# A four-layer graph network on one core: normalisation stage moved into the nucleus program, final layers in batches of four tiles

**Profile.** One profiled execution on the slowest core, in us unless ns is written; L12 is line 12 of the kernel. 1 busy time (PEld: TensorE's weight loads), 2 busy tenths in 40 slices (PEclk: granted clock), 3 DMA queues, 4 the chain that ended last, 5 costly groups with the idle time before them and its releaser, 6 DMA issues. The chain is left out here.

```text
span 3577.2 us, 40346 instructions
## 1 busy us (share of the span) xinstructions
PE 3187.1 (89%) x14944; PEld 1373.3 (38%) x15000; DVE 2657.6 (74%) x3718; ACT 2104.2 (59%) x2265; POOL 543.4 (15%) x274
## 2 busy tenths in 40 slices
PE   7799989887799999886999998869999998899978
PEld 3222222353344444433444444424444443222226
DVE  4699999676999999859999999363333324488854
ACT  2577777446899999438989996132111112477743
POOL 1267766240000000000000000020000000011100
PEclk9899999896899999998999999979999999999989
DMA  6100000212111111132111111120011105000011
GB/s 159 38 36 23 35 35 23 77 56 57 21 32 31 30 30 30 33 109 65 30 36 36 42 47 35 44 106 30 35 44 44 44 33 118 25 25 23 23 65 47
DMA packets 120341, 165.80 MB, mean 46 GB/s; under 512 B 38713, under 2 KB 72377, under 8 KB 115065
## 3 DMA queue, kind: packets, MB, share of 16 engines
q1 hardware_dynamic: 82576, 138.91, 11.3%
q0 software_dynamic: 37632, 25.17, 4.8%
HBM read 158.36 MB, written 30.87 MB: 53 GB/s over the span
## 5 line engine op out<-in xcount | busy, mean ns | idle before, releaser
L204 PE MATMUL banks<-arena 128*128 128x512 f32 (+5 forms) x3024 | 950.8, 467 | 51.7 <-DVE arena L1985 13.6
L650 PE MATMUL banks<-arena 128*32 128x512 f32 x7168 | 810.1, 599 | 64.6 <-DVE arena L529 45.1
L204 PEld LDWEIGHTS banks<-arena 128*128 128x128 f32 (+3 forms) x3024 | 455.8, 175 | 497.9 <-issue 433.8
L1336 DVE SCALAR_TENSOR_TENSOR arena<-arena 128x2048 bf16<-128x2048 f32 x272 | 641.7, 2359 | 1.1
L1473 ACT ACTIVATE arena<-arena 128x2048 uint8<-128x2048 f32 x240 | 480.1, 2000 | 141.8 <-DVE arena L1354 84.7
L1478 ACT ACTIVATE arena<-arena 128x2048 int8<-128x2048 f32 x240 | 478.7, 1994 | 0.0
L1176 PE MATMUL banks<-arena 128*128 128x512 f32 x1024 | 447.5, 595 | 14.8 <-ACT arena L1493 14.8
L650 PEld LDWEIGHTS banks<-arena 128*32 128x32 f32 x7168 | 206.8, 110 | 634.2 <-issue 385.9
L394 ACT ACTIVATE banks<-arena 128x1024 f32<-128x1024 f32 x330 | 369.1, 1119 | 123.9 <-DVE arena L529 120.3
L1127 PE MATMUL banks<-arena 128*128 128x512 bf16 (+1 forms) x1248 | 415.4, 484 | 2.9 <-issue 1.2
L529 DVE SCALAR_TENSOR_TENSOR arena<-banks,arena 128x1024 f32<-128x1024 f32 x330 | 387.9, 1217 | 12.9 <-PE banks L650 0.8
(11 more groups left out here) (172 smaller groups left out, 2655.3 us busy)
## 6 DMA issues: line engine op xcount, KB each, us to landing
arena<-adjT POOLq DMA_DIRECT2D x48, 512.0 KB, 14.3
arena<-c SPq DMA_DIRECT2D x24, 1024.0 KB, 4.6
arena<-adjT SPq DMA_DIRECT2D x16, 1024.0 KB, 6.3
arena<-adj SPq DMA_DIRECT2D x16, 1024.0 KB, 5.0
arena<-x SPq DMA_DIRECT2D x11, 1024.0 KB, 13.5
x<-arena SPq DMA_DIRECT2D x32, 256.0 KB, 2.0
y<-arena SPq DMA_DIRECT2D x32, 256.0 KB, 3.6
arena<-y SPq DMA_DIRECT2D x17, 256.0 KB, 2.6
```

Of the source, the lines that this page charges most:

```text
L204: last = nc.tensor.matmul(out, lhsT, rhs, start=(n == 0), stop=(n == len(pairs) - 1))
L650: last = nc.tensor.matmul(sums(par, b)[i * Q:(i + 1) * Q, :], Vs[:, par, jt, b * Q:(b + 1) * Q], tile_[:, i * BANK:(i + 1) * BANK], start= ...
L1336: return own.put(nc.vector.scalar_tensor_tensor(masked[:, :], Es[u][:, :], tables[u][:, PLUS, h:h + 1], Es[u][:, :], ALU.is_gt, ALU.mult, ...
```

**Old kernel.**

| what | value |
| --- | --- |
| median of 3 executions | 3580.5 us (3578.45 to 3581.01) |
| the profiled execution: time / span | 3579.06 us / 3577.2 us |
| TensorE products busy | 3187.1 us (89%) |
| VectorE busy | 2657.6 us (74%) |
| ScalarE busy | 2104.2 us (59%) |
| GpSimd busy | 543.4 us (15%) |
| mean granted clock of TensorE | 0.957 of full |

**Computes.**

```python
# layer 0: graph attention, 16 heads, + W_out, elu
# layer 1: "nucleus" steps (twice), then a layernorm with gamma and beta
for s in range(2):
    A = top_p_softmax((Xa @ W1) @ W2 @ (Xa @ W3).T, p=0.9)   # 2048 x 2048
    Xf = R @ Xf                                              # R: row-normalised S + I
    Xa = A @ Xa
    Z = Z + (Xf @ U1s[s] + Xa @ U2s[s])
Y = X + Z
layer1 = layernorm(Y) * gamma + beta
# layer 2: dot attention with the adjacency as mask
q, k, v = h @ Wq.T + bq, h @ Wk.T + bk, h @ Wv.T + bv
z = (q @ k.T) / sqrt(512) * adj;  z = where(z == 0, -10000, z)
layer2 = relu(softmax(z) @ v)
# layer 3: graph attention, 8 heads, elu, then four dense layers
out = relu(enc @ W1.T + b1)     # 512 -> 256
out = relu(out @ W2.T + b2)     # 256 -> 128
out = relu(out @ W3.T + b3)     # 128 -> 256
layer3 = out @ W4.T + b4        # 256 -> 512
```

**Patch.** The stage ahead of the dot attention becomes a class, `DotFront`, whose instruction streams are appended to those of the nucleus program. Its buffers lie where the nucleus program's have become free; one exponent buffer, one R-result buffer and the flag buffers give their place, so two R-result buffers remain instead of three, and the results are taken up two rounds behind instead of three. Within a round the transposes of the results come after six of the sixteen R products instead of ahead of them, and ScalarE moves them one pass later. The order of the last rounds is changed too. The values' and queries' products are as they were, and so are the norms, but for two normalised buffers instead of four, and one product buffer instead of two. The final layers load their weights and half of x during the heads of the graph attention, and take four tiles at a time: the first three layers' products are 512 columns wide instead of 128. Bias and first ELU work of later tiles is done ahead.

```diff
-def graph_attention(core, m, tag, heads, x_dram, adjT, w_dram, a1_dram, a2_dram, c_dram, degree):
+def graph_attention(core, m, tag, heads, x_dram, adjT, w_dram, a1_dram, a2_dram, c_dram, degree, load_next=None):
...
+            if load_next:
+                sp.wait_ge(v_ready, H)
+                load_next(sp)
...
# nucleus_steps
-    xfs = [core.take(D), core.take(D), core.take(D, m.w + 2 * KD * W2N + N)]
+    xfs = [core.take(D), core.take(D)]
...
+    front = DotFront(core, m, dead, y_drams[1], x_dram, gamma_dram, beta_dram, fold_dram[KD, :, :], bv_dram)
...
-    BEHIND = 3
-    xf_tile = lambda g: xfs[g % 3][:, :]
+    BEHIND = 2
+    xf_tile = lambda g: xfs[g % 2][:, :]
...
# sync engine, second step
+                if g == 2 * T - 1:
+                    sp.wait_ge(acc_ready, 2 * len(acc_at))
+                    sp.wait_ge(taken, 2 * T)
+                    front.load_y(sp, 0)
+                    front.load_rows(sp)
+                    front.load_x(sp, 0)
...
+                if g == 2 * T - 1:
+                    front.load_y(sp, 1)
+                    front.load_y(sp, 2)
                 if g == 2 * T:
                     sp.wait_ge(r_done, 2 * T)
                     sp.dma_start(Wv[:, :, :], wv_dram).then_inc(next_in, 16)
                     sp.dma_start(M[:, :, :], fold_dram[0:KD, :, :].rearrange("k p d -> p k d")).then_inc(next_in, 16)
+                    sp.wait_ge(m_done, 2 * T)
+                    for c in range(1, QUARTERS):
+                        front.load_x(sp, c)
             sp.wait_ge(y_stored, 16 * 2 * T)
-            sp.wait_ge(next_in, 32)
+            front.load_y(sp, QUARTERS - 1)
...
# TensorE, one round
+                r_product(g, 0, 6)
                 if i >= BEHIND:
                     post_turn(j, 0)
                     post_turn(j, 1)
-                r_product(g, 0, 12)
+                r_product(g, 6, 12)
...
# TensorE, the last round of the second step
-            post(g - 3)
-            post(g - 2)
-            r_product(g, 0, 8)
+            post_turn(g - 2, 0)
+            post_turn(g - 2, 1)
+            r_product(g, 0, 4)
             turn(g - 1, (0, 1))
...
+            r_product(g, 12, T)
             a_product(g)
-            post(g)
+            post_turn(g, 0)
+            post_turn(g, 1)
+            post_sum(g)
+            front.tensor(pe, y_ready, 2 * T, next_in, Wv, M)
...
# VectorE, after the last block
-            sum_y(2 * T - 2)
-            sum_y(2 * T - 1)
+            norms, move = front.vector(dve)
+            for t in range(T + 2):
+                norms(t)
+                if t == 1:
+                    sum_y(2 * T - 2)
+                if t == 2:
+                    sum_y(2 * T - 1)
+                if 0 <= t - 2 < T:
+                    move(t - 2)
...
# ScalarE, one round and after the last
-                    if n == 2 and i >= BEHIND:
+                    if n == 3 and i >= BEHIND:
                         move_post(j, 0)
                         move_post(j, 1)
...
+            norms, values, queries = front.scalar(act)
+            norms(0)
             move_xf(T + END)
+            norms(1)
             move_xa(T + END)
             post(T + END)
...
# mlp_out: TensorE
+            def first(c):
+                pe.wait_ge(ht_ready, (c + 1) * G)
+                for n in range(D1 // P):
+                    if c:
+                        pe.wait_ge(moved[0], 2 * c)
+                    accumulate(nc, core.bank(2 + n), [(ins.W1[:, k, n * P:(n + 1) * P], hT[:, c % 2, k]) for k in range(KD)]) \
+                        .then_inc(done[0], 1)
...
+            for c in range(NB - 1):
+                first(c)
+                turn((c + 1) * G)
+                turn((c + 1) * G + 1)
+                second(c)
+                turn((c + 1) * G + 2)
+                third(c)
+                turn((c + 1) * G + 3)
+                for t in tiles_of(c)[:2 if c == NB - 2 else G]:
+                    fourth(t)
+            first(NB - 1)
+            fourth(T - G - 2)
+            second(NB - 1)
+            fourth(T - G - 1)
+            third(NB - 1)
+            for t in tiles_of(NB - 1):
+                fourth(t)
...
# graph_layers_kernel
+            ins = MlpInputs(core, m, x3, [chunks(io[f"L3_W{n}T"]) for n in range(1, 5)], [io[f"L3_b{n}"] for n in range(1, 5)])
             hid = graph_attention(core, m, "gat3", 8, None, adjT, chunks(io["L3_W"]), io["L3_a1"], io["L3_a2"],
-                                  dram("c3", (8, N)), False)
+                                  dram("c3", (8, N)), False, ins.load_weights)
+            mlp_out(core, m, hid, ins, tiles(io["out"]))
```

More of the change, by code:

```diff
@@ L931, in nucleus_steps @@
+def nucleus_steps(core, m, XA, XS, XF, KQ, adjT, us, xa_dram, xf_dram, y_drams, keys, qk, qk_biases, wv_dram, fold_dram,
+                  x_dram, gamma_dram, beta_dram, bv_dram):
     nc = core.nc
@@ L964, in nucleus_steps @@
     Wq, Wk = U[:, 0], U[:, 1]
+    dead = type("Dead", (), {})()
+    dead.exp, dead.between, dead.masked, dead.flags = Es, B, masked, ramp + sign
+    front = DotFront(core, m, dead, y_drams[1], x_dram, gamma_dram, beta_dram, fold_dram[KD, :, :], bv_dram)
     SCALE = 1.0 / float(D) ** 0.5
@@ L979, in nucleus_steps @@
     x_in = [sem(f"xa_loaded{c}") for c in range(QUARTERS)]
-    xf_stored = [sem(f"xf_stored{u}") for u in range(3)]
+    xf_stored = [sem(f"xf_stored{u}") for u in range(2)]
     p_done, ht_ready, kq_done, kq_moved, z_done, y_ready = (sem(n) for n in (
@@ L1061, in _ @@
             store_xf(END)
-            for u in range(3):
-                sp.wait_ge(xf_stored[u], 16 * len(range(u, T, 3)))
+            for u in range(2):
+                sp.wait_ge(xf_stored[u], 16 * T // 2)
             sp.dma_start(XF[:, :, :], xf_dram.rearrange("t p d -> p t d")).then_inc(f_in, 16)
@@ L1255, in _ @@
                 round_of(g)
-            post(END - 3)
-            post(END - 2)
+            post_turn(END - 2, 0)
+            post_turn(END - 2, 1)
+            r_product(END, 0, 2)
+            post_keys(END - 2)
             turn(END - 1, (0, 1))
-            r_product(END, 0, 2)
+            r_product(END, 2, 4)
             turn(END - 1, (2, 3))
-            r_product(END, 2, 4)
+            post_sum(END - 2)
             a_product(END - 1)
@@ L1287, in _ @@
             g = T + END
-            post(g - 3)
-            post(g - 2)
-            r_product(g, 0, 8)
+            post_turn(g - 2, 0)
+            post_turn(g - 2, 1)
+            r_product(g, 0, 4)
             turn(g - 1, (0, 1))
+            r_product(g, 4, 6)
+            turn(g - 1, (2, 3))
+            post_sum(g - 2)
+            a_product(g - 1)
+            r_product(g, 6, 8)
+            post_turn(g - 1, 0)
+            post_turn(g - 1, 1)
             r_product(g, 8, 10)
-            turn(g - 1, (2, 3))
+            turn(g, (0, 1))
             r_product(g, 10, 12)
[L1295 to L1298, removed]
             turn(g, (2, 3))
-            r_product(g, 14, T)
+            post_sum(g - 1)
+            r_product(g, 12, T)
             a_product(g)
-            post(g)
+            post_turn(g, 0)
+            post_turn(g, 1)
+            post_sum(g)
+            front.tensor(pe, y_ready, 2 * T, next_in, Wv, M)
         @block.vector
@@ L1427, in later_round @@
                     start(g + 2)
-                if k == len(steps) and i >= BEHIND:
+                if k == len(steps) and BEHIND <= i < END:
                     sum_y(g - BEHIND)
@@ L1757, in _ @@
+            for t in range(2, T + 2):
+                norms(t)
+                if t - 3 == 12:
+                    act.wait_ge(y_stored, 16 * 2 * T)
                 if 0 <= t - 3 < T:
                     values(t - 3)
-                if 0 <= t - 3 - QUERY < T:
-                    queries(t - 3 - QUERY)
+                if 0 <= t - 3 - front.QUERY < T:
+                    queries(t - 3 - front.QUERY, tb)
             values(T - 1)
-            for n in range(T - 1 - QUERY, T):
-                queries(n)
@@ L1799, in nucleus_out_and_dot_front @@
-    return Y, hT, tT, V, bv, crow
+            for n in range(T - 1 - front.QUERY, T):
+                queries(n, tb)
+    return front
 def dot_attention(core, m, front, adj_dram, x_out):
@@ L1922, in _, with __init__, load_weights, load_x @@
                 out(i)
-def mlp_out(core, m, hid, x_dram, w, b, out_dram):
+class MlpInputs:
+    def __init__(self, core, m, x_dram, w, b):
+        self.x_dram, self.w, self.b = x_dram, w, b
+        D1, D2, D3 = D // 2, D // 4, D // 2
+        self.W1 = core.take(KD * D1, m.big_c).rearrange("p (k d) -> p k d", k=KD)
+        self.W2 = core.take(D1 // P * D2).rearrange("p (k d) -> p k d", k=D1 // P)
+        self.W3 = core.take(D2 // P * D3).rearrange("p (k d) -> p k d", k=D2 // P)
+        self.W4 = core.take(D3 // P * D).rearrange("p (k d) -> p k d", k=D3 // P)
+        self.b4 = core.take(D)
```

(179 more changed lines are left out.)

451 lines of the change are left out of this document (191 added, 260 removed).

**Outcome.** New time over old: 0.9872, so faster.

The changed kernel takes 3534.96 us (median of four, 3532.51 to 3536.4) against 3580.76 us beside it: ratio 0.9872, 95% interval 0.9857 to 0.9888, or 45.8 us less. The profiled execution has a span of 3532.9 us, 44.3 us shorter.

| stretch | before | after | difference |
| --- | --- | --- | --- |
| start to the nucleus program's first row maximum | 801.7 | 804.0 | +2.3 |
| from there to the end of the last sum of the nucleus program | 1519.6 | 1516.2 | -3.4 |
| to the transposes of the sixth normalised tile | 61.2 | 27.7 | -33.5 |
| to the first logits of the dot attention | 102.2 | 108.6 | +6.4 |
| dot attention and graph attention, to the first ELU of the final layers | 970.6 | 973.4 | +2.8 |

A forecast was written before the change was run, and what follows sets the result against it. VectorE was taken to bound the nucleus rounds and pace the front's tiles, TensorE to bound the dot attention. Gains of 34 + 15 + 12 = 61 us gave likeliest 3519 us, eight in ten between 3496 and 3548 us.

The forecast's parts named there:

- The main cause: End of the nucleus program: early loads, statistics and two normalised tiles turn tile 5 near 2348 us instead of 2382.5, 34 less.
- The forecast pace of 5.65 us a tile: Stage ahead of the dot attention: VectorE's work paces each tile at about 5.65 us, as tiles 2 to 5 took 16.96.
- All of it lies on the path: End of the nucleus program: the whole 34 us shortens the kernel, because TensorE bounds the dot attention behind it.
- The start of the final layers: The copy's 16.99 us wait for weights and x goes, since they load during the heads: about 15 us less.
- The batches of four tiles: Final layers' products: wide products and fewer hand-overs between engines, less a batch's longer start and end, give 12 us.
- 384 narrow products took 51.1 us, 96 wide ones 42: Final layers: 96 wide products at 0.44 us each, 42 us, replace 384 narrow ones that took 51.1 us.
- The nucleus rounds: The 31 rounds, results now two behind instead of three, hold at no change because VectorE bounds them.
- the loss of 2.5 us a round: Nucleus rounds: TensorE meets transposes before ScalarE's moves; 31 rounds cost 78 us, kernel about 3597 us; chance of slower 0.05.

**Why the prediction was right, and where its sum was off.**

The kernel became faster by 45.8 us where 61 were forecast; direction and main cause were right, two terms were too large and one was missing. By the traces, the three gains forecast as 34, 15 and 12 us came out as 33.5, 11.4 and 7.5; 10.8 us were given back at a place that the forecast held unchanged; small differences elsewhere add 2.7 us. That makes the 44.3 us between the two profiled executions.

**The main cause: the front's work was started while TensorE still had work.** From the end of the nucleus program's last sum to the sixth normalised tile it took 61.2 us before and 27.7 us after, 33.5 us less where 34 were forecast. The forecast pace of 5.65 us a tile held: from the third tile to the sixth it took 16.95 us after and 16.96 before, so the gain lies ahead of the third tile. What it is made of was shown by putting its parts back one at a time in the changed kernel. With only the norms of the first two tiles put behind the last sum the stretch was 37.0 us and the kernel took 3545.28 us, 10.0 us more than a run beside it that had them early: the norms are worth 9.3 us. With the front's loads put behind it as well the stretch was 55.6 us and the kernel took 3562.79 us: the loads are worth 18.6 us, the largest part. What is left, 5.6 us, is a remainder, put down to the joining of the two programs and not tried by itself. The shares are in this order of putting back; norms ahead of the last sum need their loads ahead of it. The prediction had counted the three as one; it did not say that the loads weigh twice as much as the norms. One load that was badly placed does not account for it: in the kernel before with the bias that stood last in the queue loaded first, VectorE's wait of 8.29 us for it went, and the kernel took 3579.88 us, no measurable change (ratio 0.9983 to 1.0003). Only 1.2 us of that wait went to later loads; 4.9 us went because VectorE then worked beside GpSimd's additions of bias rows and was slower, 41.08 us busy instead of 36.19 for the same 93 operations.

**"All of it lies on the path": this step failed.** 34 us were put into the sum as if nothing behind the front changed. Something did: the end of a layer, where one engine clears the layer's semaphores one by one, had lain between the nucleus program and the front, and moved to between the front and the dot attention. There TensorE waits 7.44 us instead of 1.03, and the granted clock, 1.00 through that stretch before, is 0.79 in the 20 us that hold the wait and 0.93 in the 40 us behind them, so the first two rows of logits take 32.4 us instead of 28.0. Together 6.4 + 4.4 = 10.8 us are given back. For the wait and the first row, 6.4 + 2.7 us (1.4 to 2.7 for the row in the four traces with this wait), the clearing is shown to be the cause: with the dot attention put in the same layer, the gap was 1.03 us and the first row took 13.97 us again. The second row's 1.7 us are not: with the final layers alone changed it was as slow (15.62 us) behind a gap of 1.03 us, and with the norms put back it took 14.00 us although the gap was 7.44. The Trainium skill, TensorE: Matmul & The Clock Gate, What's actually happening, has the array at one of two clocks, 1.2 GHz after an idle stretch and 2.4 GHz after a busy one; the trace agrees in that an idle time of 7.44 us came before the lower granted clock and one of 1.03 us did not. The run with the dot attention in the same layer took 3532.64 us, only about 2.7 us less than the one beside it, because the clearing moved on to the next boundary (the wait for loads there grew from 11.76 to 18.07 us) and the heads took 4.4 us longer, which they also did in a run without this edit. By these numbers the joining of the programs gave at most 5.6 us at the one place and took about 9 at the other; it pays because it lets the loads and norms start early.

**The start of the final layers: forecast 15 us, for loads made early; measured 11.4, and not for that reason.** From the first ELU to the first product it took 21.1 us before and 9.7 after. The prediction credited the loads made during the heads. With them put back at the start of the final layers, in the new order, the kernel took 3535.29 us and the first product came at the same moment. So the new order is enough: four tiles are put through the ELU, turned and moved, about 9.7 us of work, before the weights are waited for, and x is needed later still. In the kernel before VectorE waited for the whole of x, 4096 KB that landed 16.2 us after their issue, ahead of its first copy of a turned tile, although x is used only when a tile's result is added to it. Whether the early loads would have done as much in the old order was not tried; that this term came near its forecast is in part luck.

**The batches of four tiles: forecast 12 us, measured about 7.5** (100.9 to 93.4 us from the first product to the end). The step that was mis-sized is "384 narrow products took 51.1 us, 96 wide ones 42", a gain of 9 us: busy time fell by 6.0, from 80.7 to 74.7 us. The 51.1 us include a first group at a lower clock (36 narrow products took 6.12 us at a granted clock of 0.68, and 4.29 later at 1.00), the 42 do not, though the wide ones start at a lower clock too: the first sixteen took 9.79 us at 0.72, where sixteen took 7.03 in the front. At the later pace four narrow ones cost 4 x 4.29 / 36 = 0.477 us, and a wide one 0.44 us, so there is little to gain in each. Nor are TensorE's waits shorter in the steady state: 0.34 + 1.54 + 0.50 = 2.4 us in four tiles after, 2 x (0.58 + 0.35) = 1.9 before. Four tiles take 22.24 us instead of 23.3.

**The nucleus rounds: forecast no change, and so it is.** 41.91 us a round before, 41.93 after, with results taken up two rounds behind instead of three and the transposes inside the R products; the loss of 2.5 us a round that the forecast named as its strongest rival did not come. VectorE is busy for 41.06 of 42 us there, before and after, and waits for nothing, so it paces these rounds. From VectorE's last row maximum to the end of the last sum, where the reordered rounds lie, it is 183.8 us instead of 188.2; how much of that is the new order's was not tried.

The final layers alone, on the kernel before, gave 3563.96 us against 3585.39 beside it, and take 100.8 us from their first transposes to the end, as against 100.7 in the changed kernel: they gain the same with either front.

**What to carry to other kernels.**

When a stage is pulled forward into the program ahead of it, ask where the boundary that lay between them goes: it does not vanish, and at its new place it may stand in front of an engine that had run without a gap, and cost it the clock as well. Loads were worth most when pulled over such a seam, then the short chains that the first tiles need. A wait that is removed gives back its time only if the engine can work at full pace in it: look at what runs beside it there. Wide products gain little over narrow ones where the narrow ones, at full clock, already run close to the wide ones' pace; read that from a steady stretch, not from a mean that holds a start at a lower clock.

**What the runs showed of the hardware.**

While GpSimd added the bias rows beside it (L1655, 2356.16 to 2361.98 us in the kernel before), VectorE's additions of two 128x512 operands took 1.72 and 1.64 us; a tile later, with GpSimd idle, 0.68 and 0.69 us. Its statistics of one 128x512 operand took 0.69 us in both cases. With the bias loaded first, a 128x1 operation of VectorE on two operands took 1.12 us beside GpSimd's additions, against 0.16. The Trainium skill, SBUF — State Buffer, Who interferes with whom, has VectorE and GpSimd share a pair of ports; the trace agrees as far as it shows that VectorE's operations with two such operands more than doubled beside GpSimd's.

In the kernel before, the load of 256 KB that stood last in a queue moving about 385 GB/s took 12.1 us from issue to landing; another of 256 KB that stood first took 2.4 us.

Where one engine cleared a layer's semaphores one by one ahead of the dot attention, TensorE waited 7.44 us, and 1.03 us where no layer ended.
